# The order of two products in GpSimd's queue of a state-space and attention kernel

**Profiler page.** The page is one execution under the profiler, slowest core; times in us unless marked ns, Lnnn a source line. Parts: engine busy times, 40 slices in busy tenths (PEclk is TensorE's granted clock), DMA queues, the critical chain, the costliest instruction groups (busy, mean ns, idle before and its releaser), DMA issues. The chain is left out here.

```text
span 2108.9 us, 35829 instructions
## 1 busy us (share of the span) xinstructions
PE 1840.7 (87%) x10904; PEld 1436.0 (68%) x10905; DVE 1064.1 (50%) x1772; ACT 941.9 (45%) x2029; POOL 1209.1 (57%) x1081
## 2 busy tenths in 40 slices
PE   4797989988888898888838999999999999999996
PEld 2455555655555555565527999888888888888886
DVE  3356756777577875768534232333333333333331
ACT  2456565655455654566333333333334333333432
POOL 0577766876997769978814554444444444433342
PEclk9797999989998899997658999999999999999998
DMA  3566555765546555476215454555555555555543
GB/s 126 174 175 165 159 152 172 195 178 150 173 118 207 162 146 151 123 190 194 79 68 158 78 117 85 116 114 115 115 115 130 131 115 115 114 106 116 111 76 55
DMA packets 134591, 281.39 MB, mean 133 GB/s; under 512 B 18704, under 2 KB 18832, under 8 KB 133280
## 3 DMA queue, kind: packets, MB, share of 16 engines
q1 hardware_dynamic: 100768, 207.78, 34.4%
q0 software_dynamic: 33712, 72.24, 18.5%
HBM read 235.56 MB, written 45.22 MB: 133 GB/s over the span
## 5 line engine op out<-in xcount | busy, mean ns | idle before, releaser
L378 POOL TENSOR_TENSOR dBu<-du,bn 128x512 f32<-128x512 f32 x256 | 329.5, 1287 | 134.8 <-DVE hst L652 120.3
L1294 POOL DMA_INDIRECT out<-y,sidx x136 | 215.2, 1583 | 331.6 <-ACT y L1357 210.4
L1494 PE MATMUL bank<-w1h,xh 128*128 128x352 f32 x1088 | 367.2, 338 | 15.2 <-DVE xl L1429 15.1
L1494 PE MATMUL bank<-w1l,xh 128*128 128x352 f32 x1088 | 352.3, 324 | 0.0
L1494 PE MATMUL bank<-w1h,xl 128*128 128x352 f32 x1088 | 352.0, 324 | 0.0
L385 POOL TENSOR_TENSOR hC<-hst,cn 128x512 f32<-128x512 f32 x256 | 327.4, 1279 | 32.7 <-issue 23.3
L652 DVE TENSOR_TENSOR_SCAN hst<-bank,dBu 128x512 f32<-128x512 f32 x256 | 309.1, 1212 | 63.0 <-ACT bank L450 58.7
L1494 PEld LDWEIGHTS bank<-w1h,xh 128*128 128x128 f32 x1088 | 206.3, 190 | 31.2 <-DVE xl L1429 17.3
L1439 DVE TENSOR_TENSOR al<-bank,ah 128x384 fp32r<-128x384 f32 x136 | 75.8, 557 | 295.3 <-ACT ah L1351 295.2
L1283 POOL DMA_INDIRECT xg<-xn_scratch,gidx x136 | 150.1, 1104 | 113.4 <-POOL gidx L1279 98.7
L1357 ACT ACTIVATE y<-bank,table 128x512 f32<-128x512 f32 x136 | 93.6, 688 | 266.2 <-DMA out<-y,sidx 140.6
(11 more groups left out here) (166 smaller groups left out, 3309.8 us busy)
## 6 DMA issues: line engine op xcount, KB each, us to landing
bn<-bc_scratch SPq DMA_DIRECT2D x256, 256.0 KB, 3.8
cn<-bc_scratch SPq DMA_DIRECT2D x256, 256.0 KB, 4.5
raw<-in_w SPq DMA_DIRECT2D x72, 352.0 KB, 3.5
wqkv<-in_wqkv SPq DMA_DIRECT2D x16, 768.0 KB, 7.0
raw<-in_w SPq DMA_DIRECT2D x18, 512.0 KB, 3.8
xa<-in_x SPq DMA_DIRECT2D x4, 1024.0 KB, 8.4
xb<-in_x SPq DMA_DIRECT2D x4, 1024.0 KB, 7.8
out<-xb SPq DMA_DIRECT2D x4, 1024.0 KB, 6.7
```

The costliest lines, as they stand in the source:

```text
L378: pool.tensor_tensor(dBu[:, n % RU, :], du[:, e, :], bn[:, n % BR, :], ALU.mult).then_inc(s_dBu, 1)
L1294: pool.indirect_dma_start(out=out_d[:, :], out_offset=bass.IndirectOffsetOnAxis(ap=sidx[:, 0:1], axis=0), in_=y[:, :], in_offset=None, bou ...
L1494: ins = pe.matmul(dst[:, 0:I], xp[:, k, :], wp[par][:, k, off:off + I], start=(i == 0), stop=(i == 3 * NK - 1))
```

**Old kernel.**

| | before |
|---|---|
| median of 3 runs | 2112.66 us (2105.35 to 2119.29) |
| profiled execution | 2110.66 us, span 2108.9 us |
| busy PE, DVE, ACT, POOL | 87%, 50%, 45%, 57% of the span |
| first and last sum of states (L1003) | 100.9 and 1037.3 us |

**Task.**

```python
def step(state, xs):
    d_t, B_t, C_t, u_t = xs
    dA = jnp.exp(d_t[..., None] * A)
    state = state * dA + (d_t * u_t)[..., None] * B_t[:, None, :]
    y_t = jnp.einsum('ben,bn->be', state, C_t)
    return (state, y_t)
...
x = x + attention(layernorm(x))
x = x + ssm(ctx, layernorm(x))      # y = (scan + D * u) * silu(layernorm(x))
x = x + experts(layernorm(x))
```

**Change tried.** In each turn GpSimd computes `dBu` for two steps ahead first and `hC` of two steps back second. No operation, buffer or wait is added or taken away.

```diff
                 for b, g, s in steps():
                     n = number(b, g, s)
+                    if 0 <= n + 2 < LAST:
+                        scan_input(n + 2)
                     if 0 <= n - 2 < LAST:
                         c_product(n - 2)
-                    if 0 <= n + 2 < LAST:
-                        scan_input(n + 2)
                     if (g, s) in ((0, 11), (1, 11), (2, 7)) and 0 <= b < NB:
                         step_size(b, g + 1)
```

**Effect.** New time over old: 1.0107, so slower.

The changed kernel takes 2132.99 us (median of 4 runs, 2129.24 to 2137.7), beside 2109.01 us (2104.59 to 2119.29) for the kernel before in the same comparison: a ratio of 1.0107, 95% interval 1.0078 to 1.0136. That is slower by some 24 us. (The ratio comes from all runs of a comparison and is not the quotient of the two medians, which is 1.0114.) The profiled execution took 2129.24 us, span 2127.5 us.

The account below looks back on a forecast made before the run. The prediction took product readiness in the mixing stage as the limit, not GpSimd's time: 34 waits pushed 45 to 85 us, half absorbed, about 28 us left, giving 2140 us, range 2108 to 2180.

Parts of the forecast that it names:

- a late `hC`: Experiments' theory, mixing stage: TensorE waits at the sum because hC(n-2) stands behind a dBu that waits for scan n-1.
- an early `dBu`: Experiments' rival theory, mixing stage: dBu coming first in the turn costs, whatever that does to other work; no chance given.
- GpSimd is not short of time: Mixing stage: a step takes about 3.7 us, its two products 1287 and 1279 ns; when each is ready matters.
- An earlier dBu gains nothing: Scan: dBu comes up to 1.28 us earlier, but decay ended 58.7 of 63.0 us idle; the gain is small.
- one product to one scan and one product: GpSimd's queue, mixing stage: how much later hC comes at places without slack, 1.3 to 2.5 us each.
- the step that the prediction had worked out: Step 7 of a group: hC would end near 341.9, leaving 1.2 us of 5.3 before TensorE's sum.
- The 34 places: TensorE's 20 waits for hC (22.2 us) and ScalarE's copy's 14 (20.9 us): no slack, pushed some 45 to 85 us.
- a few more begin to wait: Mixing stage: some steps that had little slack begin to wait; no separate size given.
- The bookkeeping of slack: TensorE's sum and ScalarE's copy: many steps have slack and absorb the shift; the 34 already waiting have none.
- Half of it is absorbed: Mixing stage: TensorE, ScalarE and VectorE catch up in other waits, leaving about 28 us, near 1.3%.
- that sum: Mixing stage: 34 places without slack, each pushed by 1.3 to 2.5 us, some 45 to 85 us.
- The expert stage keeps its time: The stage after 1040 us: claimed to keep its time.

**Why the change cost 24 us, and what the prediction had right and wrong.**

The main cause: `hC(n-2)`, the product of step n-2's states with the row of C, was put behind `dBu(n+2)`, the input of a later scan, which waits for the scan of step n-1. Each product with C thus comes one product, and often one scan, later, while TensorE's sum, which stands ahead of the attention scores in TensorE's queue, comes no later. TensorE's matmuls of the sum waited for it 47.2 us instead of 21.3 us, and the mixing stage grew from 954.5 to 978.0 us. Pairing `dBu(n+2)` with `hC(n-1)`, with `dBu` still first, gave 0.9992 of the time before; a sum one step later, with GpSimd's new order kept, gave 0.9957, against 0.9947 for the same sum in the old order; pairing `hC(n-3)` ahead of `dBu(n+2)`, so that `hC` falls behind in the old order too, gave 1.0213. The run with the later sum is the one that tells a late `hC` from an early `dBu`: GpSimd's queue is that of the changed kernel, and only the time at which `hC` is needed differs.

Point by point:

- *GpSimd is not short of time; what counts is when each product is ready.* Right. The two products' busy time is unchanged (657 us before, 658 us after), and GpSimd can idle 158 us for the scan without loss when the sum comes a step later.
- *An earlier dBu gains nothing, since the scan waits for the decay.* Right: of the scan's 57.0 us of idle time after, 56.2 us were ended by the decay, as 58.7 of 63.0 us before.
- *The loss comes by one product to one scan and one product (1.3 to 2.5 us).* Right: over all steps the median `hC` ended 5.0 us after the end of its scan before the change, and 7.3 us after the change; in the step that the prediction had worked out, 1.2 us of slack were forecast and 1.25 us were left. The larger part of the new waits is the scan: with a fourth `dBu` buffer, so that `dBu` no longer waits for scan n-1, the weight loads' wait for `hC` fell from 56.9 to 30.7 us, and the ratio from 1.0107 to 1.0019. The fourth buffer in the old order gave 1.0018, so the order then cost nothing measurable.
- *The 34 places that already waited are each pushed by 1.3 to 2.5 us, 45 to 85 us in all, and a few more begin to wait.* This is the step that failed. The 34 places were 20 waits of TensorE's weight loads for `hC` and 14 of ScalarE's copy of the states. The copy does not wait for `hC` but for TensorE's sum, and it waited 14 times before and after, 20.9 and 21.5 us. Of TensorE's 20 waits, 14 were still there and grew by 0.4 us each, from 19.1 to 25.2 us in all; 6 of 3.0 us in all were gone. The loss came from places that had had a little slack: 34 new waits of 0.2 to 1.8 us, 31.7 us in all. Together that is 48 waits instead of 20, and 34.7 us more (56.9 instead of 22.2). The bookkeeping of slack had looked at the steps already late, and the cost was mostly in those just on time.
- *Half of it is absorbed, about 28 us are left.* Near in size (24 us), but by luck: half of 45 to 85 us is 22 to 42 us, the waits added were fewer than that sum had them, more of them was absorbed, and a cost that the sum did not have came on top. TensorE's other waits did shrink as it waited more at the sum: for ScalarE's copy of one tile's transposed attention weights, ahead of the next transposes, from 54.1 to 42.9 us. So of the 25.9 us more at the sum its idle time in the stage kept only 5.4 us (954.5 less 821.30, against 978.0 less 839.40). The other 18.1 us of the 23.5 stand in TensorE's busy time, for the same number of matmuls. The granted clock fell with it, from 0.88 to 0.86 of the higher of its two levels: by the traces' clock records TensorE was busy at the lower level for 208.9 us of the stage before and for 240.2 us after. As four matmuls of the sum took 1.11 us at the lower level and 0.66 us at the higher, these 31.3 us are worth, by estimate, some 13 of the 18.1 us; the rest stays open. The Trainium skill, "TensorE: Matmul & The Clock Gate", Part 1, says that the clock is set by how busy the engine was of late. The trace agrees in one place, where the clock fell at 562.06 us, within a wait of 1.93 us at the sum; no run here holds the clock apart from the waits.
- *The expert stage keeps its time.* Right, within 5 us: 1066.5 us behind the last sum, 1071.4 us before.

That the product waits although its own input is there is the order of a queue: in one place `hC` ended 4.2 us later than it could have, behind two products and the 1.69 us for which the `dBu` ahead of it waited for a scan that `hC` did not need. The Trainium skill, "Advanced Engine Details and Errata", Sequencer and Instruction Queues, has engine instructions pushed into a queue, where they wait for their semaphores; the timeline agrees, with GpSimd idle for those 1.69 us.

**What to carry to other kernels.**

When two operations of one queue are swapped, write the queue out as a run and not by turns, and note for each operation behind which wait it now stands: a swap in a turn of a software pipeline moves one of them by a whole step. Then look at its consumer for slack, above all at the steps that are just in time; those already late may get little later (here by 0.4 us each). A buffer more that loosens the wait in front (1.0019 here, where the old order with it gave 1.0018), or a consumer one step later (0.9957 and 0.9947), can make such an order harmless.

**What had not been expected.**

- GpSimd's idle time ahead of `dBu` rose by 62.4 us (134.8 to 197.2) for a loss of 24 us, and with the sum a step later it still stood at 174.7 us in a kernel faster than before: an idle time that says little of the cost.
- Over the mixing stage TensorE's busy time goes with the waits of its matmuls at the sum: 808 us at 6.2 us of waits and a granted clock of 0.89 (kernel before, sum one step later), 821 us at 21.3 us and 0.88 (kernel before), 839 us at 47.2 us and 0.86 (changed kernel), 844 us at 67.5 us and 0.86 (`hC(n-3)` ahead of `dBu(n+2)`). That the waits bring the clock down is argued from this, and not shown apart from it.
- A clock drop can be seen within such a wait. Four matmuls of the sum in the timeline after:

```profile
558.70 0.66 PE L1003 MATMUL bank<-cst,hC 128*128 128x128 f32 x4 [0.53 <-POOL hC L385]
...
562.40 1.11 PE L1003 MATMUL bank<-cst,hC 128*128 128x128 f32 x4 [1.93 <-POOL hC L385]
```

  Behind a wait of 1.93 us the same four take 1.11 instead of 0.66 us; the granted clock is 1.00 from 540 to 562.06 us and 0.50 from there to 572.30 us. The kernel before shows the same drop at this place (1.11 us at 557.58, behind 2.60 us), so it is no part of the difference there.
